# SiLU on ScalarE in one pass, with hand-placed table loads, in a gated delta-rule and ternary FFN kernel

### What does this kernel compute?

```python
def short_conv(x, w):                       # 4 taps along the tokens
    out = xp[:, 0:Tn, :] * w[:, 0]
    for i in range(1, KC):
        out = out + xp[:, i:i + Tn, :] * w[:, i]
    return jax.nn.silu(out)
q, k, v = (short_conv(x @ W, conv) for W, conv in ...)
g = jnp.exp(-jax.nn.softplus(x @ Wfa @ Wfb + dt_bias) * jnp.exp(A_log))
q, k = _l2norm(q) * DK ** (-0.5), _l2norm(k)     # rsqrt(sum of squares + 1e-6)
# scan over tokens:
S = S * gt[..., None]
delta = (vt - einsum('bhk,bhkv->bhv', kt, S)) * bt[..., None]
S = S + kt[..., None] * delta[:, :, None, :]
o = einsum('bhk,bhkv->bhv', qt, S)
# then: o * rsqrt(mean(o*o) + eps) * norm_w * sigmoid(x @ Wga @ Wgb), and @ Wo
```

### Which lines change?

Each of q, k and v goes through one ScalarE activation Silu that writes kq or vv; the tanh, its buffer th and VectorE's multiplications are gone. QK_EPS is 1e-6 and the factor 0.25 of ssk4 is gone. Table sets are loaded by explicit instructions: the logarithm and exponential set behind the reads of the gate, the SiLU set behind the gate's last exponential. SiLU of v comes behind that load; the split of the weights' high part moves up behind the gate's logarithm; the copy M of the 32-token inverse step comes ahead of SiLU of k and q.

```diff
-                A(th[:, i, :], acc[:, i, :], ACT.Tanh, scale=0.5).then_inc(S[f"tanh_{n}"], 1)
+                if n == "k":
+                    before(act, u, "diag_mm", "lv1_mm", "kl2", "ksq_ok", "kq1")
+                elif n == "q":
+                    before(act, u, "diag_mm", "kq1")
+                else:
+                    before(act, u, "vT_mm")
+                dst = vv[:, :] if n == "v" else kq[:, i, :]
+                A(dst, acc[:, i, :], ACT.Silu).then_inc(S[f"silu_{n}"], 1)
...
+            def log_tables():
+                nc.scalar.preload_act_table_set("natural_log_exp_and_others")
+            def silu_tables():
+                nc.scalar.preload_act_table_set("silu_and_others")
...            # ScalarE's step
                 if c:
                     gate_parts(c)
+                    if a.h > 1:
+                        log_tables()
...
                 if c and a.h > 0:
                     gate_exp(c)
                     gate_ln(c)
+                if e:
+                    split(e, p)
...
                 if b:
                     inv_m(b, 8)
-                tanh(a, "v")
                 query_squares(a, p)
                 spare(a.h, 8)
                 if b:
                     inv_m(b, 16)
                 if c and a.h > 0:
                     gate_out(c)
+                    silu_tables()
+                silu(a, "v")
                 spare(a.h, 16)
-                if c:
-                    tanh(c, "k")
-                if e:
-                    split(e, p)
+                if b:
+                    inv_m(b, 32)
+                if c:
+                    silu(c, "k")
                 if b:
                     gate2(b)
-                    inv_m(b, 32)
-                if c:
-                    tanh(c, "q")
+                if c:
+                    silu(c, "q")
                 spare(a.h, 32)
                 if c and a.h == 0:
+                    log_tables()
                     gate_exp(c)
                     gate_ln(c)
...            # ScalarE's first head
                 gate_ln(first)
-                tanh(first, "k")
-                gate_out(first)
                 now(act, gu, "ga_mm")
                 A(gaT[:, :], bM[:, :], ACT.Copy).then_inc(S["ga_ok"], 1)
+                gate_out(first)
+                silu_tables()
+                silu(first, "k")
                 tap(first, "v")
-                tanh(first, "q")
+                silu(first, "q")
...            # VectorE's step
-                fill = {2: ("", "k1"), 4: ("k2", "k3"), 8: ("", "q1"), 16: ("q2", "q3"), 32: ("", "01")}
+                fill = {2: ("", "k1"), 4: ("k2", "k3"), 8: ("", "q1"), 16: ("q2", "q3"), 32: ("", "")}
...
-                    if what == "01":
-                        silu(c, 0)
-                        silu(c, 1)
-                    elif what:
+                    if what:
                         conv(c, what[0], int(what[1]))
...
-                    if h == 16:
-                        silu(a, 2)
```

More of the change, by code:

```diff
@@ L66 @@
 LN_EPS = 1e-5
-QK_EPS = 4e-6
+QK_EPS = 1e-6
 O_EPS = 1e-6
@@ L144, in build @@
         acc = sb("acc", [P, 3, TOK])
-        th = sb("th", [P, 3, TOK])
         kq = sb("kq", [P, 2, TOK])
@@ L164, in build @@
         ssk = sb("ssk", [P, NC])
-        ssk4 = sb("ssk4", [P, NC])
         rec = sb("rec", [P, NC])
@@ L207, in build @@
                    "rb_mm", "gg_mm"],
-            "ACT": ["tap_k", "tap_q", "tap_v", "g_read", "g_exp", "g_ln", "g_ready", "tanh_k", "tanh_q", "tanh_v",
+            "ACT": ["tap_k", "tap_q", "tap_v", "g_read", "g_exp", "g_ln", "g_ready", "silu_k", "silu_q", "silu_v",
                     "ksq_ok", "v_norm", "q64_ok", "aq_ok", "ax_ok",
@@ L212, in build @@
             "DVE": [f"cv{j}_{n}" for j in (1, 2, 3) for n in "kqv"]
[1 row of a table removed]
+                   + ["ssk_ok", "rec_ok", "b2_ok", "kq1", "kq2", "kq4", "kq8",
                       "kq16", "kq32", "kq64", "kq128", "ev0", "ev1", "ev2", "ev4", "ev8", "ev16", "ev32",
@@ L795, in gate_out, with silu @@
                 A(G[1][:, :], gbuf[:, :], ACT.Exp, scale=sm[:, C_A:C_A + 1]).then_inc(S["g_ready"], 1)
-            def tanh(u, n):
+            def silu(u, n):
                 i = "kqv".index(n)
                 now(act, u, f"cv3_{n}")
-                before(act, u, f"silu_{n}")
-                A(th[:, i, :], acc[:, i, :], ACT.Tanh, scale=0.5).then_inc(S[f"tanh_{n}"], 1)
+                if n == "k":
[6 more added lines that the diff above has]
+                A(dst, acc[:, i, :], ACT.Silu).then_inc(S[f"silu_{n}"], 1)
             def key_copies(u):
@@ L1062, in conv @@
                 STT(a, s, sm[:, c0 + 3 - j:c0 + 4 - j], a, ALU.mult, ALU.add).then_inc(S[f"cv{j}_{n}"], 1)
[L1064 to L1075, removed]
             def first(u):
@@ L1091, in norms @@
                 before(ve, u, "nh_ok")
-                TS(ssk[:, :], first_columns(bY[:, NC * H:]), QK_EPS, None, ALU.add)
-                TS(ssk4[:, :], first_columns(bY[:, NC * H:]), QK_EPS, 0.25, ALU.add, ALU.mult).then_inc(S["ssk_ok"], 1)
+                TS(ssk[:, :], first_columns(bY[:, NC * H:]), QK_EPS, None, ALU.add).then_inc(S["ssk_ok"], 1)
                 now(ve, u, "ssk_ok")
@@ L1359, in first_head @@
                 ternary(0, 1)
-                silu(u, 0)
-                silu(u, 1)
                 ternary(1, 0)
@@ L1452, in norms @@
                 before(gp, u, "v_norm")
-                GT(nh[:, :], ssk4[:, :], const(K_HALF, NC), ALU.pow).then_inc(S["nh_ok"], 1)
+                GT(nh[:, :], ssk[:, :], const(K_HALF, NC), ALU.pow).then_inc(S["nh_ok"], 1)
             def scaled_masks(u, i):
```

### What does the profiler show before the change?

One profiled execution on the slowest core, in us unless ns is written; L12 is line 12 of the kernel. 1 busy time (PEld: TensorE's weight loads), 2 busy tenths in 40 slices (PEclk: granted clock), 3 DMA queues, 4 the chain that ended last, 5 costly groups with the idle time before them and its releaser, 6 DMA issues.

```text
span 581.0 us, 17566 instructions; the slowest of 8 cores (573.9 to 581.0 us)
## 1 busy us (share of the span) xinstructions
PE 518.1 (89%) x6738; PEld 407.5 (70%) x6738; DVE 440.1 (76%) x965; ACT 343.9 (59%) x704; POOL 325.8 (56%) x438
## 2 busy tenths in 40 slices
PE   2867779999999999999999898989898999999996
PEld 1556667776767676767777776767676777777774
DVE  6996797879797979797968787888888878753212
ACT  3544575767576767675757576767676757614120
POOL 2057584666666666665747474757575747451101
PEclk9987889999999999999989898999999989999997
DMA  8710010101000001010000101010101000000001
GB/s 248 261 38 2 0 33 2 38 3 38 2 18 23 25 15 32 10 37 3 10 30 7 33 6 34 7 34 7 34 7 33 7 2 5 5 2 6 2 1 37
DMA packets 6418, 16.51 MB, mean 28 GB/s; under 512 B 960, under 2 KB 3136, under 8 KB 5824
## 3 DMA queue, kind: packets, MB, share of 16 engines
q1 hardware_dynamic: 6336, 15.39, 8.5%
HBM read 14.86 MB, written 0.52 MB: 26 GB/s over the span
## 4 chain that ended last, share of the span: by engine, by line
PE 55%; DVE 22%; issue 16%; DMA 3%; ACT 2%; POOL 1%; SPq 1%; DVEq 1%; POOLq 0%; ACTq 0%
PE bank L424 8%; PE bank L450 5%; PE bank L466 5%; PE bank L358 5%; DVE kq L1075 5%; PE bank L441 4%; DVE acc L1062 3%; PE bank L359 3%; PE bank L360 3%; PE bank L688 3%; DMA slots<-wdn_dram 3%; DVE KQ L1113 3%; PE bank L541 3%; PE bank L516 2%; PE bank L394 2%
## 5 line engine op out<-in xcount | busy, mean ns | idle before, releaser
L1429 POOL TENSOR_TENSOR G<-G 128x256 f32<-128x256 f32 (+2 forms) x96 | 65.3, 681 | 99.2 <-PE bank L424 61.7
L1062 DVE SCALAR_TENSOR_TENSOR acc<-bank,sm,acc 128x510 f32<-128x510 f32 x144 | 106.6, 740 | 6.3 <-ACT acc L773 5.0
L1113 DVE TENSOR_TENSOR KQ<-KQ,G 128x512 f32<-128x512 f32 (+1 forms) x112 | 76.2, 680 | 10.2 <-PE bank L424 8.8
L1437 POOL TENSOR_TENSOR KL<-KL,G 128x256 f32<-128x256 f32 x96 | 74.3, 774 | 5.5 <-PE bank L433 5.5
L1447 POOL TENSOR_TENSOR osq<-osq,qsq 128x512 f32<-128x512 f32 x16 | 20.4, 1274 | 92.8 <-ACT osq L894 92.8
L450 PEld LDWEIGHTS bank<-Tm,L 64*64 64x64 f32 x1280 | 44.3, 134 | 33.0 <-issue 32.3
L773 ACT ACTIVATE acc<-bank,sm 128x512 f32<-128x512 f32 x48 | 33.0, 687 | 55.0 <-issue 43.3
L424 PE MATMUL bank<-KQ,KL 128*64 128x64 f32 x1280 | 55.7, 230 | 8.6 <-DVE AQc L1119 5.8
L466 PE MATMUL bank<-M,Tt 64*64 64x64 f32 x1152 | 60.1, 224 | 0.0
L424 PEld LDWEIGHTS bank<-KQ,KL 128*64 128x64 f32 x1280 | 45.0, 139 | 20.9 <-issue 16.9
L450 PE MATMUL bank<-Tm,L 64*64 64x64 f32 x1280 | 54.5, 224 | 2.3
(11 more groups left out here) (158 smaller groups left out, 1278.8 us busy)
## 6 DMA issues: line engine op xcount, KB each, us to landing
wraw<-wh_dram SPq DMA_DIRECT2D x16, 448.0 KB, 3.3
wo<-wo_dram SPq DMA_DIRECT2D x1, 2048.0 KB, 19.7
slots<-wup_dram SPq DMA_DIRECT2D x1, 1024.0 KB, 9.5
slots<-wgt_dram SPq DMA_DIRECT2D x1, 1024.0 KB, 12.7
slots<-wdn_dram SPq DMA_DIRECT2D x1, 1024.0 KB, 15.3
wgb<-wgb_dram SPq DMA_DIRECT2D x16, 64.0 KB, 1.8
xt<-x_dram SPq DMA_DIRECT2D x1, 512.0 KB, 3.5
out_dram<-xt SPq DMA_DIRECT2D x2, 256.0 KB, 2.1
```

What stands on the lines that cost most here:

```text
L1062: STT(a, s, sm[:, c0 + 3 - j:c0 + 4 - j], a, ALU.mult, ALU.add).then_inc(S[f"cv{j}_{n}"], 1)
L1113: TT2(o, o, g, ALU.mult).then_inc(S[f"kq{2 * h}"], 1)
L1429: GT(G[2 * h][:, :].unsqueeze(2), g2[:, :, 0, :], g2[:, :, 1, :], ALU.mult)
L1437: GT(o, s, g, ALU.mult).then_inc(S[f"kl{2 * h}"], 1)
```

### What were the times without the change?

| | us |
|---|---|
| median of the timed runs | 582.16 |
| profiled execution, its own time | 582.76 |
| its span, slowest core (all cores 573.9 to 581.0) | 581.0 |
| TensorE busy (89% of the span) | 518.1 |
| VectorE busy (76%) | 440.1 |
| ScalarE busy (59%) | 343.9 |
| GpSimd busy (56%) | 325.8 |
| VectorE's SiLU of k and q, line 1075, 32 times | 40.6 |
| ScalarE's tanh of k, q and v, line 802, 48 times | 30.0 |

### Faster or slower?

New time over old: 0.9568, so faster.

| | us |
|---|---|
| median before | 582.16 |
| median after | 557.05 |
| ratio of after to before, 95% interval | 0.9568 [0.9549, 0.9587] |
| span of the profiled execution, slowest core, before and after | 581.0, 555.5 |

Some executions were in a slower state, with a lower granted clock on some cores; every time and ratio here is of the others, the fast runs. The kernel is 25 us faster, about twice the 12.7 us that were forecast. One step of the kernel after, in the timeline, with the lines that answer to the earlier trace rows: start us, us, engine, line, operation, tiles, idle before.

A forecast was written before the change was run, and what follows sets the result against it. The prediction took a chain through TensorE, VectorE and short gaps as the bound: 0.85 us a head over 14 heads gives 12 us, prologue and last head perhaps 1 us more, so 569.5 us, range 563 to 577.

The forecast's parts named there:

- the price of a head: Wait before the 128-token level product (L441): it can begin some 0.85 us earlier a head, 12 us over 14 heads.
- GpSimd as the next limit: L441 also needs GpSimd's KL update, ended at 320.42 behind wlo, so it begins about 320.5 instead of 321.37.
- v: Taking v's SiLU multiplication off VectorE frees VectorE earlier, but TensorE's own sequence covers that; no gain counted.
- The delay of M: ScalarE, 32-token step: load and SiLU of v end at 315.80, M's copy had started at 315.66; 0.15 us hides behind GpSimd.
- The forecast's other side: ScalarE: SiLU pass 1.9 us, M 1.4 us late, a head loses 0.6 us, near 590 us; slower by over 2%: 0.07.

### Why was the prediction right in direction and too small?

**Main cause.** The two SiLU multiplications of k and q stood on VectorE ahead of the last KQ update, and the 128-token level product waited for that update. With one VectorE pass each for k and q put back into the new kernel, and all else new, it took 582.96 us against 582.92 for the kernel before: they carry the whole gain. It has two parts of about equal size on the slowest cores, over 13 heads. The stretch that holds the wait, from the 64-token product of the inverse to the 128-token level product, got shorter by 11.9 us (40.05 to 28.18). The stretch behind it, up to the product with AX, got shorter by 11.9 us as well (44.71 to 32.86), of which 10.8 are the low clock (44.71 less 13 times 2.61 for heads at the full clock). The other 1.1 us is 2.61 a head at the full clock before and 2.53 after, and no run here shows where that comes from.

**The step that failed: the price of a head.** The prediction priced the wait alone, some 0.85 us a head and 12 us in all, and took the work behind it as unchanged, without a reason. The wait came out close to that, 11.9 us over 13 heads; the work behind it did not stay the same. The trace of the kernel before showed otherwise: behind the wait, 7 of 13 heads on the slowest core took 4.1 to 4.2 us at a granted clock averaging about 0.59, the others 2.6 at 1.00. The product's four instructions at 1.68 us were such a slow case (1.13 in a head of the old kernel at the full clock, 1.10 now), and the prediction used that line only for its start. With the old kernel's wait left as long as it was but filled with TensorE products that nobody reads, no head was slow, the 13 steps took 10.75 us less, and the device time fell from 582.92 to 574.29 us. That is the missing term: 8.6 us by the device times, 10.75 by the steps of the slowest core. TensorE had been busy for 1.9 of 3.2 us before the clock fell from 2.4 to 1.2 GHz. The Trainium skill, "TensorE: Matmul & The Clock Gate", section "What's actually happening", says that the gate follows how busy the engine has been recently and that activity releases it; the run with the wait filled agrees.

**GpSimd as the next limit: right, but only just, and a little mis-sized.** The prediction said that the product would then wait for GpSimd's KL update behind wlo, the low part of the weights, and start 0.85 us earlier. In the new kernel KL ends at 278.53, KQ at 278.27, and the product starts at 278.63. It came 0.98 us earlier in the 12 of the 13 heads that have wlo (mostly 3.16 to 2.18 us behind the 64-token product of the inverse), 1.6 us more over the 12 than 0.85 each. The KL update itself got shorter: 0.84 us beside VectorE's pair, 0.58 without, and 0.85 again with only q's pass put back on VectorE. TensorE's own products were the next limit close behind: the last head, which has no wlo, takes 2.10 us for the same stretch.

**v: borne out, not tested alone.** Its multiplication was said to be covered by TensorE's sequence. The rest of the step, in which it stood, took 300.12 us over 13 heads before and 299.58 after, and the run with k and q put back, but v left with ScalarE, gained nothing.

**ScalarE: right.** SiLU takes 626 ns, as tanh did. The table load by hand takes 1.28 us and SiLU of v started 0.02 us behind it. The Trainium skill, "ScalarE: Activation LUTs", section "What ACT_TABLE_LOAD costs", gives 1283 ns, as measured here, and a drain of about 1380 ns on top, which this trace does not show; the measurement decides. The delay of M was put at 0.15 us and hidden; the stretch that holds it took 300.12 us before and 299.58 after. That hung on the order: with M behind SiLU of k and the gate's tanh, TensorE waited 0.96 us a head for it and the kernel took 566.12 us instead of 557.05.

**The forecast's other side** was a SiLU pass three times as long as tanh. It did not happen.

**Open:** which heads get the low clock. In the kernel before, TensorE was busy for the same 1.9 of 3.2 us ahead of heads that got the low clock and of heads that did not. With the passes put back, the stretch with the wait was 3.28 us in nearly all heads, and 4 to 8 of 13 on a core ran slow behind it, in runs of neighbours. No run here separates what picks them.

### What carries over to other kernels?

Where a change closes a TensorE wait in a repeated step, read the granted clock and the length of the stretch behind the wait in several repetitions, and price both; here the clock was a third of the gain by the device times and 44% of it on the slowest cores. Before moving a pass between engines, see which long instruction on the neighbour it runs beside: a VectorE pass with two SBUF operands that was issued during GpSimd's wlo ended 0.55 us behind it, whether it was issued 0.59 or 1.30 us into it. And when ScalarE takes over work, let the copies that TensorE waits for go first: that order was worth 9 us.

### What did the runs show of the hardware?

Behind a wait of 1.2 us in a stretch of 3.2 us TensorE's clock fell in 4 to 8 of 13 heads a core, at 1.54 us each (4.15 on average, (44.71 - 6 x 2.61) / 7, against 2.61 us), and as often when the same wait came back. With TensorE kept busy in that wait it never fell. With one pass put back, TensorE waited 0.68 us and no head fell; nor did any with 0.96 us of idle ahead of the 32-token product, in another stretch. A VectorE pass of 0.68 us took 2.05 us beside wlo, and the profile shows the time for which it was held up as its own duration.
